# Node attention: the place of the value products in TensorE's order of a step

### What is the reference?

```python
# x: (4, 256, 128); H = 16 heads, KV = 4, D = 64, K_NODES = 4, TOP_K = 2
tk_vals, tk_idx = jax.lax.top_k(logits, TOP_K)
tk_w = jax.nn.softmax(tk_vals, axis=-1)
...
for n in range(K_NODES):
    p = pos[..., n]
    c = cos_c[p]
    s = sin_c[p]
    qr = q * c + _rotate_half(q) * s
    kr = k * c + _rotate_half(k) * s
    scores = jnp.einsum('bhid,bhjd->bhij', qr, kr) * SCALE
    mk = member[..., n][:, :, None, :]
    scores = jnp.where(causal[None, None] & mk, scores, NEG)
    probs = jax.nn.softmax(scores, axis=-1)
    outs.append(jnp.einsum('bhij,bhjd->bhid', probs, v))
outs = jnp.stack(outs, axis=3)
gathered = jnp.take_along_axis(outs, tk_idx[..., None], axis=3)
y = (tk_w[..., None] * gathered).sum(axis=3)
y = y.transpose(0, 2, 1, 3).reshape(B, N, H * D)
return y @ wo
```

### What does the change do?

In each step, TensorE's `weigh(s - 2)` is issued ahead of `score(s + 1)`, where it stood behind it. `turn(s - 1)` and `project_q(s + 3)` keep their place at the end of the step. No operation is added or taken away, and no wait is changed; the other engines' programs are the same.

```diff
                 pe.wait_ge(turns_ready, 2)
                 score(0)
                 for s in range(STEPS):
+                    if s >= 2:
+                        weigh(s - 2)
                     if s + 1 < STEPS:
                         score(s + 1)
-                    if s >= 2:
-                        weigh(s - 2)
                     if s >= 1:
                         turn(s - 1)
                     if s + AHEAD < STEPS:
```

### What does the profiler show before the change?

How to read it: one execution, slowest core, us unless ns; L and a number is a source line. 1 busy time by engine, 2 the same in 40 slices (tenths; PEclk the granted TensorE clock), 3 DMA queues, 4 the chain that set the end, 5 groups by cost and what they waited for, 6 DMA issues and landing times. The chain is left out here.

```text
span 1774.0 us, 24906 instructions
## 1 busy us (share of the span) xinstructions
PE 1327.7 (75%) x8819; PEld 1023.1 (58%) x8819; DVE 1040.9 (59%) x2283; ACT 737.6 (42%) x1623; POOL 450.5 (25%) x428
## 2 busy tenths in 40 slices
PE   5898889888685995864764975748756868968885
PEld 3677677767563664642544963545633865744763
DVE  5787778778255676234556536443454829626744
ACT  4677777777131663321330221004214326535441
POOL 2888888886102000120101310010001010000000
PEclk7989899999787897886886986769977988989897
DMA  8112111210100000620002510000020002000100
GB/s 273 37 48 57 38 53 45 68 39 1 61 1 16 21 1 1 191 79 0 1 14 94 181 40 1 1 0 1 1 93 1 1 1 46 2 0 13 34 1 12
DMA packets 33403, 69.58 MB, mean 39 GB/s; under 512 B 6081, under 2 KB 17601, under 8 KB 32769
## 3 DMA queue, kind: packets, MB, share of 16 engines
q1 hardware_dynamic: 32256, 65.76, 12.1%
q0 software_dynamic: 1024, 2.23, 0.5%
HBM read 58.74 MB, written 5.18 MB: 36 GB/s over the span
## 5 line engine op out<-in xcount | busy, mean ns | idle before, releaser
L188 POOL TENSOR_TENSOR rstd<-spread,minus_half 128x4 f32<-128x4 f32 x36 | 36.8, 1023 | 969.3 <-DVE spread L170 969.3
L938 PE MATMUL l0h_scores<-l0h_k_rot,l0h_q_slots 128*128 128x128 f32 (+1 forms) x1024 | 203.5, 349 | 0.0
L938 PEld LDWEIGHTS l0h_scores<-l0h_k_rot,l0h_q_slots 128*128 128x128 f32 x1024 | 169.5, 208 | 13.8
L1014 ACT ACTIVATE l0h_scores<-l0h_scores,l0h_top 128x128 f32<-128x128 f32 (+1 forms) x256 | 100.7, 394 | 13.6 <-DVE l0h_top L1098 13.4
L1143 POOL TENSOR_TENSOR l0h_k_part<-large_weights,l0h_sines 128x512 f32<-128x512 f32 x64 | 81.1, 1268 | 43.5 <-PE l0h_scores L938 30.7
L1144 POOL TENSOR_TENSOR l0h_k_rot<-large_weights,l0h_cosines 128x512 f32<-128x512 f32 x64 | 81.0, 1265 | 0.0
L1092 DVE TENSOR_TENSOR l0h_q_slots<-l0h_q_rot,l0h_chosen 128x1024 f32<-128x1024 f32 x64 | 78.4, 1225 | 0.5 <-issue 0.3
L912 PE MATMUL l0h_projected<-XT,l0h_wq 128*128 128x256 f32 x256 | 69.0, 394 | 7.6 <-DVE l0h_q_rot L1083 4.8
L1468 ACT ACTIVATE l0n_probs<-l0n_scores,l0n_top 128x256 f32<-128x256 f32 x128 | 53.8, 483 | 39.1 <-DVE l0n_top L1499 38.9
L1098 DVE TENSOR_REDUCE l0h_top<-l0h_scores 128x2 f32<-128x256 f32 (+1 forms) x128 | 65.0, 548 | 6.5 <-PE l0h_scores L938 6.5
L1024 ACT ACTIVATE l0h_probs<-l0h_scores,l0h_share 128x128 f32<-128x128 f32 (+1 forms) x128 | 46.8, 417 | 50.7 <-DVE l0h_share L1105 50.7
(11 more groups left out here) (763 smaller groups left out, 3612.8 us busy)
## 6 DMA issues: line engine op xcount, KB each, us to landing
l1e_experts<-in_l_experts SPq DMA_DIRECT2D x16, 768.0 KB, 4.4
l0e_experts<-in_l_experts SPq DMA_DIRECT2D x15, 578.0 KB, 4.2
l0h_chosen<-l0h_chosen_dram SPq DMA_DIRECT2D x64, 128.0 KB, 3.0
large_weights<-l0a_k_dram SPq DMA_DIRECT2D x32, 128.0 KB, 3.0
small_weights<-in_w_l_ffn SPq DMA_DIRECT2D x1, 4016.0 KB, 13.3
l0h_pos<-l0h_pos_dram SPq DMA_DIRECT2D x56, 64.0 KB, 2.1
large_weights<-in_w_l_xattn SPq DMA_DIRECT2D x1, 2632.0 KB, 8.8
l3f_late<-l3f_values SPq DMA_DIRECT2D x2, 1040.0 KB, 7.0
```

Source lines behind the costliest of these rows:

```text
L938: mm = nc.tensor.matmul(at[:, slot], q_slots[:, s % 2, slot, part, i * P:(i + 1) * P], k_rot[:, s % 2, part, 0:KEYS[i][1]], start=False, s ...
L1014: last = nc.scalar.activation(one, one, ACT.Exp, bias=top[:, s % 2, i, slot:slot + 1], accum_out=total[:, s % 2, i, slot:slot + 1])
```

### How fast was the old version?

| what | value |
| --- | --- |
| median of 3 runs | 1776.47 us (1774.34 to 1777.71) |
| the profiled execution's own time | 1775.83 us |
| span of the profiled execution | 1774.0 us |
| granted TensorE clock, mean of the span | 0.859 |
| TensorE (PE) busy | 1327.7 us, 75% |
| VectorE (DVE) busy | 1040.9 us, 59% |
| ScalarE (ACT) busy | 737.6 us, 42% |
| GpSimd (POOL) busy | 450.5 us, 25% |

### What happened to the run time?

Change in run time: +0.26%.

| | median | runs |
| --- | --- | --- |
| before | 1776.47 us | 9, 1774.12 to 1778.19 |
| after | 1779.86 us | 9, 1776.34 to 1782.20 |

The ratio is 1.0026 with a 95% interval of 1.0015 to 1.0037: the change makes the kernel slower by 0.26%, 3.4 us. The profiled execution after has a span of 1777.3 us and a mean granted clock of 0.858, against 1774.0 us and 0.859. In this pair of executions the stage itself took 6.5 us longer (its transposes run from 56.4 to 449.6 us, against 59.1 to 445.8 us), and the part ahead of it, which the change doesn't touch, was 2.7 us shorter.

The account below looks back on a forecast made before the run. The prediction took TensorE's order to pace the stage between one 3.3 us stall per head. An earlier start (2 us gained) against a gap (4.6 us lost at most) gave -2 to +2.6 us, taken as +0.5: 1777 us, within 1771 to 1783.

Parts of the forecast that it names:

- The value product can't run inside the stall, and TensorE starts 0.14 us earlier: Each head's stall: the product's operand comes behind the same sines; starting 0.14 us earlier gains 2 us over 14 heads.
- TensorE's order paces the stage between the stalls: Between a head's stalls, TensorE works through its steps almost without a gap, so its order sets this stage's pace.
- A gap of 0.33 us ahead of the masks, hidden in the stall before, costs up to 4.6 us: Step behind each stall: the gap now follows the value product, costing 4.6 us at most over 14 heads.
- The value product finds its operand ready in the undisturbed steps: Undisturbed steps: the probabilities' copy ends at 307.37 us, the projection ahead of the product at 307.66 us, a 0.29 us margin.
- The scores come later, and VectorE reaches them late enough to lose nothing: Scores behind the moved value product: they come under 1 us later, and VectorE loses nothing by it.
- No word on the clock: The whole stage: the prediction had no term for TensorE's clock and said turns and projections keep their time.
- 1777 us, 1771 to 1783, no change likeliest: Whole kernel: 1777 us forecast; chances 0.21 faster by over 0.2%, 0.54 within 0.2%, 0.25 slower by over 0.2%.
- the gap's term: Ahead of the mask products behind each stall: a 0.33 us gap no longer hidden, up to 4.6 us over 14 heads.
- the sum: Whole stage: the predicted gains and losses together came to between -2 and +2.6 us, taken as +0.5 us.
- The rival named: Value product's weight load waits behind the semaphore: 0.1 to 0.2 us in each of 64 steps, 1783 to 1789 us; no separate chance.

### Why the time came within the predicted range, and which steps failed

The cause: the new order costs 3.4 us because TensorE falls to 1.2 GHz behind most of the stalls of this stage, and what the order does to such heads is a loss. With most of each stall taken up by products without a use, so that the clock stayed at 2.4 GHz in 25 of 26 heads, the two orders took 1762.37 us (after) and 1762.74 us (before), and the heads of the two had the same lengths, 24.15 or 24.44 us. Without these products, a head with a stretch of 1.2 GHz takes mostly 1.2 to 3 us more, and the new order has more of that time: in the two traces, over 13 heads, 51 us against 41 us, and in the mean granted clock of all runs 0.8584 (9 runs) against 0.8593 (23 runs, taken later), a difference that hardly clears the scatter of single runs (0.857 to 0.861, and 0.857 to 0.862).

The loss has two parts. More time at 1.2 GHz made 3.8 of the 4.55 us by which the 13 heads of the two profiled executions differ. Over all runs it is less: the time at 1.2 GHz, twice the missing share of the clock times the span, is 503 us in the mean after and 499 us before, and among the runs of one kernel the time rises by about 0.32 us for each us of it, which makes an estimated 1.4 of the 4 us by which the means differ. The other part is a chain in the heads with a stretch: the scores end later, as the value product stands ahead of them, GpSimd's key rotation waits for them for 1.22 us instead of 0.54 us, its reduction of the next sines' angles comes later, ScalarE's fold of these angles, which stands ahead of its exponents, waits for that (0.55 us, where before such heads had no wait there), and the head takes 25.6 us instead of 25.45 us. With the reduction put ahead of the rotation on GpSimd, which takes the fold's wait off the path, the new order had the shorter heads at equal clock, 23.84 against 24.20 us without a stretch and 25.2 against 25.4 us with a short one. It still took 1772.13 us against 1770.52 us, at a lower clock, 0.8598 against 0.8630; the 1.6 us lie within the spread of the runs. How the loss divides between the two parts is so known only roughly. Why the new order draws long stretches more often (4 against 2 of 13 heads, and 5 against 1 with the reduction ahead of the rotation, one trace each) is not settled, and nothing here tested it.

Step by step:

- *The value product can't run inside the stall, and TensorE starts 0.14 us earlier.* Right: its operand comes from ScalarE behind the sines, and TensorE's first work begins 8.55 us after their start instead of 8.69 us.
- *TensorE's order paces the stage between the stalls.* Wrong where the clock is full: 8.1 us of gaps in front of the masks went away with the new order, and heads without a stretch still took 24.15 us. There the fold's wait for GpSimd's reduction paced them: with the reduction put ahead of the rotation they took 23.84 us.
- *A gap of 0.33 us ahead of the masks, hidden in the stall before, costs up to 4.6 us.* Wrong: the wait booked there fell from 9.9 to 1.8 us, eight gaps of 0.2 us. Behind a stall at full clock the masks follow the value product without a gap.
- *The value product finds its operand ready in the undisturbed steps.* Nearly: one wait of 0.28 us a head is seen, of the weight load in the step right ahead of the stall, and the product behind it shows no idle time.
- *The scores come later, and VectorE reaches them late enough to lose nothing.* This is the main step that failed, and the chain above came through it. VectorE's own wait for the scores rose from 1.8 to 9.2 us, up to 2.0 us in a head with a long stretch; with the reduction put ahead of the rotation it was still 8.7 us while the heads were shorter at equal clock, so it isn't what made them longer. GpSimd, which the step left out, waits for the scores too, since it may overwrite the rotated keys only behind them: its waits rose from 25.4 to 41.0 us (9.0 of these 15.6 us it waited less in front of its rounding of the next angles), and ScalarE's behind it from 5.3 to 11.6 us.
- *No word on the clock.* The row that showed the stall also had the masks behind it at 0.61 us for four, against 0.39 us in an undisturbed step: the 1.2 GHz were there to be read. A stage with stalls of 3.3 us was summed as if its clock were fixed.
- *1777 us, 1771 to 1783, no change likeliest.* The time, 1779.86 us, lies in the range; slower by over 0.2%, which had a chance of 0.25, is what came, with 0.26% just beyond that line (interval 0.15 to 0.37%). That it lies so near is in part luck: the gap's term, up to +4.6 us, was hardly there, without it the sum would have been about -2 us, and the +3.4 us came from terms that the sum lacked. The rival named, a weight load that waits in each of 64 steps, isn't what happened: it waits 28 times, half of them in the stalls and half for 0.28 us.

The Trainium skill, in "TensorE: Matmul & The Clock Gate", Part 1 on the clock gate, tells of two states of the clock, half and full, and says that the number of slow products changes from run to run of one kernel. The trace agrees with the first, with 0.50 in the stretches and 1.00 outside them; the 23 runs of before fit the second, with mean clocks of 0.857 to 0.862.

### What carries over to other kernels?

Whoever moves work ahead of a product delays all that waits for the product: list every engine that waits on its semaphore, those that wait to overwrite an operand too, and follow each to the next stall. Where an engine's clock follows its stalls, compare two orders head by head within the same granted clock before reading a small difference as a cost of the order, and then ask separately whether the order changed the clock. Here the stall was worth more than the order: 11 products without a use in each of 14 heads took 13 us off the kernel, about four times what the change cost.

### What did the runs show of the hardware?

- Two executions of one kernel differ by their clock: 23 runs of before lay between 1770.99 and 1779.14 us, with mean granted clocks from 0.862 to 0.857.
- One fp32 product of 128 columns leaves two records: 24 of them were 48, and took 5.62 us; 11 were 22, and took 2.62 us.
- A change on GpSimd alone moved TensorE's clock: its last operation of the sine reduction, put ahead of a key rotation, raised the mean granted clock of the old order from 0.8593 to 0.8630. By the 0.32 us for each us at 1.2 GHz, that is an estimated 4 to 5 of the 5.6 us that it gained.
- TensorE fell to 1.2 GHz behind idle times of 2.71 us and 3.30 us, and behind one of 1.88 us in the kernel with 24 products ahead of the scores; there 5 of 13 heads had such a stretch and 8, behind idle times as long, had none.
